# Moving the weight check's reloads from the GpSimd queue to the SyncE queue, and one check per block from behind a block's start to ahead of it

## Chip, core and metric

One core of a Trainium2 chip runs the whole program. The metric is the device time of one execution in microseconds. TensorE (PE) multiplies, VectorE (DVE) and ScalarE (ACT) work on the tiles, SyncE (SP) issues nearly all transfers, GpSimd (POOL) issues the rest. Each engine takes its own instructions in the order in which they are written, and semaphores tie the engines together.

## What is computed

```python
# a bidirectional decayed scan over time gives num and den per channel; its result is the input of the FFN
base = sigmoid(r) * (num / max(den, 1e-8))
h = einsum('bsd,fd->bsf', mix, W1)                 # W1: 4096 x 1024
a = gelu(clip(round(h / 0.1), qmin, qmax) * 0.1)
x = x + einsum('bsf,df->bsd', a, W2)               # W2: 1024 x 4096
```

x is 4 x 1024 x 1024 in float32. W1 and W2 hold only signed powers of two from 1/16 to 1, and zero.

## The kernel before

**Blocks.** The 4 x 1024 rows are cut into 8 blocks of 512 rows (`n` = 0 to 7). A block is a hidden stage (8 steps `s` of W1), with a first part of the output product laid into it, and an output stage (8 tiles `d` of W2). From block 1 on both use a scheme of seven products instead of eight on quarters of the matrices: `products_15`, `products_26`, `products_73` and `product_4` on PE for each step. While PE works on block n, ACT and DVE turn PE's results into the next operands and also prepare the input of block n+1, eight tiles of scan (`part(0..3, g)` on DVE, `tile_group(g)` on ACT). The operands of the next block are written by `convert` on DVE and `operands_hi` on ACT, in the output stage.

**Chain at a block's start.** PE runs `products_15(n, 0)`, 32 matmuls, and then waits in `products_26(n, 0)` for `s_seed`, which ACT gives with `seed(hid(n, 0))` (line 1092). DVE gives `s_u4` with `seed_u4` (line 1607) for `products_73`.

**The check.** The fast method is exact only if each weight is such a power of two times 64 in an int8. So 64 pieces of W1 and W2 of 512 KB, eight a block (`at` = 0 to 63), are read in float32 and compared. All pieces use one buffer, `chk_full`, and so form a chain: the load into `chk_full`, `check_i8(at)` on ACT (line 1180, writes int8), `check(at)` on DVE (line 1714, compares, gives `s_chk`), and only then the load of piece `at+1`. The buffer is also the upper half of the scratch `tq` in the first part of a block, so the first load of each block also waits for `s_glo`. Pieces 0 to 7 are loaded by SP (`load_check`, line 500), pieces 8 to 63 by POOL (line 700), whose queue has nothing else to do by then. For block n with `at` = 8n, pieces `at` and `at+1` are checked in the middle, `at+2` to `at+5` in the output stage, and the last two, `at+6` and `at+7`, at the start of block n+1; there ACT runs

```python
seed(hid(n, 0))
spill_p5(hid(n, 0))
check_i8(at - 2)
quantise11(n, 0)
seed(hid(n, 1))
spill_p5(hid(n, 1))
check_i8(at - 1)
```

**The orders.** Every engine's order is written out by hand in `chained_block` (ACT and DVE), in `ffn_block` (SP) and in the program of PE. SP's order mixes 410 loads of weights into a ring of eight slots (`ring_load`, line 438), the scan's inputs (`load_tile`, lines 452 and 453), residuals (`residual`, line 466) and stores (`store`, line 489); an entry that waits holds back all that follow it. At the end of the output stage ACT runs `tile_group(g0 + CT)`, the first scan tile of block n+2, between `operands_hi(n + 1, 2)` and `operands_hi(n + 1, 3)`; it takes the previous half's sum too if that tile is of a late half. DVE's share of that tile, `part(0, g0 + CT)`, stands ahead of `residual_sum(n, 7)`.

Of the kernel before, what the change touches and what calls it, by code (L numbers as in the profile page):

```python
# [38 lines left out]
def adaln_ffn_kernel(nc, x, fside, cond, w, u, w1, w2, out):  # L39
    B, HALVES, CT, _, T = x.shape  # L40
    TD = cond.shape[1]
    STEPS = w1.shape[0]
# [18 lines left out]
    with ExitStack() as ctx:  # L61
# [3 lines left out]
        def sem(name):  # L65
            return ctx.enter_context(nc.semaphore(name))
# [175 lines left out]
        s_res = [sem(f"s_res{k}") for k in range(2)]  # L242
        s_store = [sem(f"s_store{k}") for k in range(2)]
        s_chkload = sem("s_chkload")
        s_chkmore = sem("s_chkmore")
        s_chki8 = sem("s_chki8")
        s_chk = sem("s_chk")
        s_w2sum = sem("s_w2sum")
# [166 lines left out]
        def _(sp):  # L415
# [79 lines left out]
                sp.dma_start(out[n // 2, 1 - n % 2, d][:, H:T], y_out[:, 1, H:T]).then_inc(s_store[1], 16)  # L495

            def load_check(at):
                if at > 0:
                    sp.wait_ge(s_chk, at)
                sp.dma_start(chk_full[:, :], w1_full[at // 4 % STEPS].rearrange("p (i m) -> i p m", i=4)[at % 4]).then_inc(  # L500
                    s_chkload, 16)

            def store_sums(s):
# [60 lines left out]

            def ffn_block(n):
                nxt = n + 1 < BLOCKS
                g0 = CT * (n + 1)
                ring_load()
                if nxt:
                    load_tile(g0 + 1)  # L570
                ring_load()
                if n == 1:
                    load_check(LAST)
                for s in range(1, SPLIT + 1):
                    ring_load(3)
                    if s == 1:
                        store(n - 1, DT - 2)
                        store(n - 1, DT - 1)
                    if nxt and s == 2:
                        load_tile(g0 + 2)  # L580
                    if s == SPLIT:
                        for c in range(4):
                            load_quad(n, 0, c)
                    ring_load()
                ring_load(5)
                if nxt:
                    load_tile(g0 + 3)
                ring_load()
                store_quad(n, 0, 0)
                ring_load(3)  # L590
                load_quad(n, 1, 0)
                if nxt:
                    load_tile(g0 + 4)
                ring_load(2)
                store_quad(n, 0, 3)
                store_quad(n, 0, 1)
                ring_load(2)
                store_quad(n, 0, 2)
                load_quad(n, 1, 3)
                load_quad(n, 1, 1)  # L600
                store_quad(n, 1, 0)
                ring_load(2)
                load_quad(n, 1, 2)
                if nxt:
                    load_tile(g0 + 5)
                ring_load(3)
                store_quad(n, 1, 3)
                store_quad(n, 1, 1)
                ring_load(2)
                store_quad(n, 1, 2)  # L610
                if nxt:
                    load_tile(g0 + 6)
                ring_load(2)
                ring_load(4)
                residual(n, 0)
                residual(n, 1)
                if nxt:
                    load_tile(g0 + 7)
                ring_load(2)
                store(n, 0)  # L620
                residual(n, 2)
                ring_load(2)
                store(n, 1)
                residual(n, 3)
                ring_load(2)
                store(n, 2)
                residual(n, 4)
                if n + 2 < BLOCKS:
                    load_tile(g0 + CT)
                store(n, 3)  # L630
                residual(n, 5)
                ring_load()
                store(n, 4)
                residual(n, 6)
                ring_load()
                store(n, 5)
                residual(n, 7)
                ring_load(2)

            ffn_first()  # L640
# [37 lines left out]
        @block.gpsimd  # L678
        def _(pool):
            for s in range(STEPS):  # L680
                g = (0, 2, 1, 3, 4, 5, 6, 7)[s]
                pool.wait_ge(s_r[s % 2], 16 * (s // 2 + 1))
                pool.dma_start(w1_half[g], w1_full[g]).then_inc(s_w1cast[g], 16)
                if s % 2 == 1:
                    pool.dma_start(w2_half[s // 2], w2_full[s // 2]).then_inc(s_w2cast[s // 2], 16)
            for d in range(DT // 2, DT):
                pool.wait_ge(s_h0, FPS * (d - 1))
                pool.dma_start(w2_half[d], w2_full[d]).then_inc(s_w2cast[d], 16)
            for s in range(STEPS):
                pool.wait_ge(s_y, 2 + s)  # L690
                for r, h, k in ((WP1, 0, 0), (WP2, 0, 1), (WP4, 1, 1)):
                    g, pair = w1_pair(s, h)
                    pool.wait_ge(s_w1cast[g], 16)
                    pool.dma_start(w1s[s][:, r, :, :], w1_quads[g][:, pair, :, k, :]).then_inc(s_w1copy[s], 16)
            for at in range(DT, BLOCKS * DT):
                pool.wait_ge(s_chk, at)
                if at % DT == 0:
                    pool.wait_ge(s_glo, 4 * quad_unit(at // DT, SPLIT))
                full = w1_full if at < 4 * STEPS else w2_full
                pool.dma_start(chk_full[:, :], full[at // 4 % STEPS].rearrange("p (i m) -> i p m", i=4)[at % 4]).then_inc(  # L700
                    s_chkmore, 16)
            for d in range(DT):
                pool.wait_ge(s_w2cast[d], 16)
            for s in range(STEPS):
                pool.wait_ge(s_w1copy[s], 16 * 3)
# [292 lines left out]
        def _(act_e):  # L998
# [171 lines left out]

            def check_i8(at):
                n = at // DT
                if at < DT:
                    act_e.wait_ge(s_chkload, 16 * (at + 1))
                else:
                    act_e.wait_ge(s_chkmore, 16 * (at - DT + 1))
                act_e.wait_ge(s_gelu, half_of(n, SPLIT - 1 if n > 0 and at % DT < 2 else LAST, 1) + 1)
                if at > 0:
                    act_e.wait_ge(s_chk, at)
                sc.activation(chk_i8, chk_full[:, :], ACT.Copy, scale=W_SCALE).then_inc(s_chki8, 1)  # L1180
# [27 lines left out]
            def chained_block(n, nxt, g0, at):  # L1208
                seed(hid(n, 0))
                spill_p5(hid(n, 0))  # L1210
                check_i8(at - 2)
                quantise11(n, 0)
                seed(hid(n, 1))
                spill_p5(hid(n, 1))
# [82 lines left out]
                if nxt:  # L1297
                    reciprocal(g0 + 7, s_gate, g0 + 8)
                    operands_hi(n + 1, 2)
                    if n + 2 < BLOCKS:  # L1300
                        tile_group(g0 + CT)
                    operands_hi(n + 1, 3)
                check_i8(at + 5)
                if not nxt:
                    check_i8(at + 6)
                    check_i8(at + 7)

            hidden_block0(CT)
# [11 lines left out]
            reciprocal(CT + 7, s_gate, CT + 8)  # L1320
            check_i8(5)
            operands_hi(1, 3)
            tile_group(2 * CT)
            for n in range(1, BLOCKS):
                chained_block(n, n + 1 < BLOCKS, CT * (n + 1), DT * n)
# [40 lines left out]
        def _(dve):  # L1366
# [384 lines left out]
            def output_block0(g0):  # L1751
                weight_sums2(0)
                convert(1, 0)
                check(0)
                residual_sum(0, 0)
                part(3, g0 + 4)
                residual_sum(0, 1)
                part(0, g0 + 5)
                check(1)
                convert(1, 1)  # L1760
                weight_sums2(1)
                part(1, g0 + 5)
                residual_sum(0, 2)
                check(2)
                part(2, g0 + 5)
                part(3, g0 + 5)
                weight_sums2(2)
                residual_sum(0, 3)
                part(0, g0 + 6)
                check(3)  # L1770
                part(1, g0 + 6)
                part(2, g0 + 6)
                residual_sum(0, 4)
                part(3, g0 + 6)
                weight_sums2(3)
                part(0, g0 + 7)
                check(4)
                part(1, g0 + 7)
                residual_sum(0, 5)
                part(2, g0 + 7)  # L1780
                part(3, g0 + 7)
                convert(1, 2)
                divide(g0 + 7)
                check(5)
                convert(1, 3)
                residual_sum(0, 6)
                part(0, g0 + CT)
                residual_sum(0, 7)

            def chained_block(n, nxt, g0, at):  # L1790
                def mix(t, *parts):
                    if nxt:
                        for p in parts:
                            part(p, g0 + t)

                seed_u4(hid(n, 0))
                check(at - 2)
                mix(0, 1, 2)
                quantise22(n, 0)
                check(at - 1)  # L1800
# [93 lines left out]
                    convert(n + 1, 3)  # L1894
                    check(at + 5)
                residual_sum(n, 6)
                if n + 2 < BLOCKS:
                    part(0, g0 + CT)
                if nxt:
                    residual_sum(n, 7)  # L1900

            hidden_block0(CT)
# [142 lines left out]
```

## Time and profile before

| | |
|---|---|
| time, median of 3 runs | 1751.64 us (1750.86 to 1754.63) |
| the profiled execution | 1751.64 us, span 1749.8 us, mean granted clock 0.984 |
| PE busy | 1657.6 us, 95% of the span |
| DVE busy | 1292.3 us, 74% |
| ACT busy | 932.8 us, 53% |
| POOL busy | 54.2 us, 3% |

Busy time is the time in which an engine executes. The granted clock is the share of full speed (2.4 GHz) that TensorE's clock gate gave; 0.50 is 1.2 GHz. In a timeline a row is a run of like instructions: start in us, duration in us, engine, line, operation, tiles, number, and in brackets the idle time ahead of it with what ended it.

### The profile page before, as it was taken

What the parts mean: (1) busy time and instruction counts of PE and PEld (TensorE: products, weight loads), DVE (VectorE), ACT (ScalarE), POOL (GpSimd) and SP (SyncE); (2) the same over time, 40 slices, a digit from 0 to 9 for tenths busy, and PEclk for the clock granted to TensorE, in tenths of its full rate; (3) what the DMA queues carried; (4) which work ended last, traced back from release to release, by engine and by line L of the source; (5) the groups of instructions that cost most, each with busy time, mean ns of one, the idle gap of its engine ahead of it and who ended that gap; (6) DMA issues with size and microseconds to landing.
All of it is one profiled execution on the core that took longest, in us unless ns stands there. A gap on an engine that the chain in (4) does not pass through costs nothing. (4 is left out here: it accounts for less than half of the span.)

```text
span 1749.8 us, 30785 instructions
## 1 busy us (share of the span) xinstructions
PE 1657.6 (95%) x12258; PEld 1202.6 (69%) x12258; DVE 1292.3 (74%) x1787; ACT 932.8 (53%) x1450; POOL 54.2 (3%) x100
## 2 busy tenths in 40 slices
PE   1579999899999999999999999999999999999998
PEld 0124444688748886688847887588856888488874
DVE  8977876588697867888787886978778776855222
ACT  3357532574746646375656637377463755455140
POOL 0000020000000000000000000000000000000000
PEclk9689999999999999999999999999999999999999
DMA  9858885758566684758756684766847576466734
GB/s 246 196 151 236 290 297 195 245 198 291 171 219 206 217 271 139 261 181 278 234 184 211 202 265 147 251 212 234 269 151 242 185 261 221 162 200 192 230 121 157
DMA packets 153461, 376.97 MB, mean 215 GB/s; under 512 B 15328, under 2 KB 44256, under 8 KB 152800
## 3 DMA queue, kind: packets, MB, share of 16 engines
q1 hardware_dynamic: 142560, 322.50, 55.1%
q0 software_dynamic: 10752, 52.43, 11.5%
q8 instruction: 99, 1.62, 0.4%
q14 instruction: 50, 0.41, 0.1%
HBM read 347.61 MB, written 67.11 MB: 237 GB/s over the span
## 5 line engine op out<-in xcount | busy, mean ns | idle before, releaser
L748 PE MATMUL ps<-mo,w_ring 128*128 128x256 f16 x6272 | 696.9, 273 | 11.5 <-ACT ps L1092 6.4
L748 PEld LDWEIGHTS ps<-mo,w_ring 128*128 128x128 f16 x6272 | 613.6, 98 | 90.3 <-issue 14.3
L891 PE MATMUL ps<-act,w_ring 128*128 128x512 f16 x1760 | 383.3, 379 | 0.0
L811 PE MATMUL ps<-act,w_ring 128*128 128x256 f16 x3136 | 348.1, 273 | 0.0
L811 PEld LDWEIGHTS ps<-act,w_ring 128*128 128x128 f16 x3136 | 306.4, 98 | 36.0
L891 PEld LDWEIGHTS ps<-act,w_ring 128*128 128x128 f16 x1760 | 172.2, 98 | 203.2
L1651 DVE SCALAR_TENSOR_TENSOR act<-a,act 128x1024 f16<-128x1024 f32 x72 | 88.0, 1222 | 96.1 <-ACT act L1152 96.1
L1180 ACT ACTIVATE q<-tt 128x1024 int8<-128x1024 f32 x64 | 67.1, 1048 | 165.6 <-DMA tt<-in_w_dram 165.6
L1142 ACT ACTIVATE a<-q 128x1024 f32<-128x1024 int16 x128 | 135.3, 1057 | 16.2 <-DVE act L1651 11.1
L1092 ACT ACTIVATE ps<-ps 128x512 f32<-128x512 f32 x70 | 40.7, 581 | 157.5 <-PE ps L748 95.6
L1714 DVE SCALAR_TENSOR_TENSOR tt<-q,tt 128x1024 f32<-128x1024 int8 x64 | 78.1, 1221 | 51.3 <-ACT q L1180 51.0
L1607 DVE SCALAR_TENSOR_TENSOR ps<-sp,ps 128x512 f32<-128x512 f32 x70 | 48.5, 693 | 91.3 <-issue 39.5
L877 PE MATMUL ps<-act,w_ring 128*128 128x512 f16 x512 | 112.5, 383 | 3.3 <-DVE xy L1695 3.3
L725 PE MATMUL ps<-mo,w_ring 128*128 128x512 f16 x128 | 45.1, 532 | 70.5 <-DVE mo L1536 37.1
L877 PEld LDWEIGHTS ps<-act,w_ring 128*128 128x128 f16 x512 | 50.4, 99 | 65.2 <-issue 6.1
L725 PEld LDWEIGHTS ps<-mo,w_ring 128*128 128x128 f16 x128 | 16.0, 130 | 99.0 <-issue 54.6
L738 PE MATMUL ps<-mo,w_ring 128*128 128x512 f16 x384 | 83.0, 379 | 0.0
L1509 DVE SCALAR_TENSOR_TENSOR ND<-EE,bonus,ND 128x1024 f32<-128x1024 f32 x64 | 81.8, 1279 | 1.6
L1489 DVE TENSOR_TENSOR_SCAN ND<-decay,back,ND 128x512 f32<-128x512 f32 x64 | 81.9, 1280 | 0.6
L1493 DVE TENSOR_TENSOR_SCAN ND<-decay,back,ND 128x512 f32<-128x512 f32 x64 | 81.6, 1276 | 0.0
L1662 DVE TENSOR_TENSOR tt<-a 128x1024 f32<-128x1024 f32 x28 | 34.3, 1225 | 58.8 <-ACT a L1142 58.8
L1152 ACT ACTIVATE act<-a 128x1024 f16<-128x1024 f32 x72 | 75.9, 1054 | 1.4
(122 smaller groups left out, 1682.9 us busy)
## 6 DMA issues: line engine op xcount, KB each, us to landing
w_ring<-w1s SPq DMA_DIRECT2D x168, 512.0 KB, 4.3
w_ring<-w_half SPq DMA_DIRECT2D x130, 512.0 KB, 4.9
w_ring<-w2s SPq DMA_DIRECT2D x56, 512.0 KB, 4.9
tt<-in_w_dram POOLq DMA_DIRECT2D x56, 512.0 KB, 5.2
V<-in_fside_dram SPq DMA_DIRECT2D x64, 256.0 KB, 5.3
R<-in_x_dram SPq DMA_DIRECT2D x64, 256.0 KB, 5.4
w_half<-in_w_dram POOLq DMA_DIRECT2D x16, 1024.0 KB, 8.4
xy<-in_x_dram SPq DMA_DIRECT2D x64, 256.0 KB, 4.9
```

The costliest lines, as they stand in the source:

```text
L738: mm = pe.matmul(bank[4 * (s % 2) + j][:, :], w1_ring[:, k, f, c, :], mix0[:, c, p, :], start=(c == 0 and p == 0), stop=(c == CT - 1 and p ...
L748: mm = pe.matmul(dst[:, f, :], wp_ring[:, k, r, f, q, :], mo[:, op, q, p, :], start=(fresh and f == 0 and q == 0 and p == 0), stop=(q == K ...
L811: mm = pe.matmul(dst[:, i, :], wy_ring[:, k, i, 2 * s + j, :], ao[:, s, op, j, p, :], start=(fresh and i == 0 and s == 0 and j == 0 and p ...
L877: mm = pe.matmul(y_ps[y][:, :], w2_ring[:, k, f, :], act[:, FPS * s + j, p, :], start=(h == 0 and f == 0 and p == 0), stop=(h == 1 and f = ...
L891: mm = pe.matmul(bank[d][:, :], w2_ring[:, k, FPS * (s - SPLIT) + j, :], act[:, act_at(n, s) + j, p, :], start=(s == SPLIT and j == 0 and ...
L1142: sc.activation(a32[:, 2 * h:2 * h + 2, :], q16[:, s % 2, 2 * h:2 * h + 2, :], ACT.Gelu_apprx_tanh, scale=QSTEP).then_inc(s_gelu, 1)
L1152: sc.activation(act[:, f:f + 2, 0, :], a32[:, 2 * h:2 * h + 2, :], ACT.Copy, scale=ACT_SCALE).then_inc(s_ahi, 1)
L1489: v.tensor_tensor_scan(DEN[:, k, :][:, ::-1], dec(b, c), DEN[:, k, :][:, ::-1], back[:, k, 1:2], ALU.mult, ALU.add).then_inc(s_dbwd, 1)
L1493: v.tensor_tensor_scan(NUM[:, k, :][:, ::-1], dec(b, c), NUM[:, k, :][:, ::-1], back[:, k, 0:1], ALU.mult, ALU.add).then_inc(s_nbwd, 1)
L1509: v.scalar_tensor_tensor(out=ND[:, k, :, :], in0=EE[:, k, :, :], scalar=bonus[:, b, c:c + 1], in1=ND[:, k, :, :], op0=ALU.mult, op1=ALU.ad ...
L1651: v.scalar_tensor_tensor(out=act[:, f:f + 2, 1, :], in0=a32[:, 2 * h:2 * h + 2, :], scalar=ACT_SCALE, in1=act[:, f:f + 2, 0, :], op0=ALU.m ...
L1714: v.scalar_tensor_tensor(out=chk_full[:, :], in0=chk_i8, scalar=1.0 / W_SCALE, in1=chk_full[:, :], op0=ALU.mult, op1=ALU.not_equal, accum_ ...
```

## The change

- SP issues all 64 check loads. `load_check(at)` takes W2 for pieces from 32 on and, for the first piece of a block, the wait on `s_glo`. POOL's loop and the semaphore `s_chkmore` go.
- In SP's order of block n, `load_check` stands at eight places: piece `at-1` near the start, `at` and `at+1` in the middle, `at+2` to `at+6` in the output stage. Each waits for the check before it, and what follows it in the order waits too.
- Piece `at+6` is now checked at the end of block n: on ACT `check_i8(at+6)` follows `check_i8(at+5)`, ahead of the next block's first `seed`; on DVE `check(at+6)` comes before `residual_sum(n, 7)`.
- ACT's `tile_group(g0 + CT)` moves from before `operands_hi(n + 1, 3)` to behind `check_i8(at+6)`; DVE's `part(0, ...)` of that tile moves to the start of the next block, ahead of `seed_u4`.

```diff
@@ load_check, SP
             def load_check(at):
+                full = w1_full if at < 4 * STEPS else w2_full
                 if at > 0:
                     sp.wait_ge(s_chk, at)
-                sp.dma_start(chk_full[:, :], w1_full[at // 4 % STEPS].rearrange("p (i m) -> i p m", i=4)[at % 4]).then_inc(
+                if at % DT == 0 and at > 0:
+                    sp.wait_ge(s_glo, 4 * quad_unit(at // DT, SPLIT))
+                sp.dma_start(chk_full[:, :], full[at // 4 % STEPS].rearrange("p (i m) -> i p m", i=4)[at % 4]).then_inc(
                     s_chkload, 16)
@@ ffn_block, SP
-                if n == 1:
-                    load_check(LAST)
+                load_check(at - 1)
...
                 ring_load(5)
+                load_check(at)
...
                 load_quad(n, 1, 0)
+                load_check(at + 1)
...
                 store_quad(n, 1, 1)
+                load_check(at + 2)
...
                     load_tile(g0 + 7)
+                load_check(at + 3)
+                if not nxt:
+                    load_check(at + 4)
                 ring_load(2)
                 store(n, 0)
                 residual(n, 2)
                 ring_load(2)
                 store(n, 1)
                 residual(n, 3)
+                load_check(at + 4 if nxt else at + 5)
                 ring_load(2)
                 store(n, 2)
                 residual(n, 4)
                 if n + 2 < BLOCKS:
                     load_tile(g0 + CT)
+                if not nxt:
+                    load_check(at + 6)
                 store(n, 3)
                 residual(n, 5)
+                load_check(at + 5 if nxt else at + 7)
                 ring_load()
                 store(n, 4)
...
                 residual(n, 7)
+                if nxt:
+                    load_check(at + 6)
                 ring_load(2)
@@ POOL
-            for at in range(DT, BLOCKS * DT):
-                pool.wait_ge(s_chk, at)
...
-                    s_chkmore, 16)
@@ chained_block, ACT
                 spill_p5(hid(n, 0))
-                check_i8(at - 2)
                 quantise11(n, 0)
...
                     operands_hi(n + 1, 2)
-                    if n + 2 < BLOCKS:
-                        tile_group(g0 + CT)
                     operands_hi(n + 1, 3)
                 check_i8(at + 5)
+                check_i8(at + 6)
+                if n + 2 < BLOCKS:
+                    tile_group(g0 + CT)
                 if not nxt:
-                    check_i8(at + 6)
                     check_i8(at + 7)
...
                 operands_hi(1, 3)
+                check_i8(6)
                 tile_group(2 * CT)
@@ output_block0 and chained_block, DVE
                 residual_sum(0, 6)
-                part(0, g0 + CT)
+                check(6)
                 residual_sum(0, 7)
...
+                mix(0, 0)
                 seed_u4(hid(n, 0))
-                check(at - 2)
                 mix(0, 1, 2)
...
                 residual_sum(n, 6)
-                if n + 2 < BLOCKS:
-                    part(0, g0 + CT)
                 if nxt:
+                    check(at + 6)
                     residual_sum(n, 7)
```

## Rows read from the trace of the kernel before

**Rows 1.** The page: busy us, share of the span and instructions of each engine.
```profile
PE 1657.6 (95%) x12258; PEld 1202.6 (69%) x12258; DVE 1292.3 (74%) x1787; ACT 932.8 (53%) x1450; POOL 54.2 (3%) x100
```

**Rows 2.** Waits of PE: who was waited for, us in total, times, longest.
```profile
PE ps L748 <- ACT ps L1092: 6.4, 3, 4.4
PE ps L748 <- DVE q L1619: 4.5, 6, 0.9
```

**Rows 3.** Timeline of PE alone at the starts of blocks 1 and 6.
```profile
322.80 22.41 PE L748 MATMUL ps<-mo,w_ring 128*128 128x256 f16 x189 [4.37 <-ACT ps L1092]
...
1363.69 3.65 PE L748 MATMUL ps<-mo,w_ring 128*128 128x256 f16 x32 [1.79 <-ACT ps L1092]
```

**Rows 4.** Timeline, all engines, start of block 6.
```profile
1331.26 0.61 ACT L1025 ACTIVATE EE<-V 128x512 f32<-128x512 f32 x1
...
1333.01 0.19 ACT L1048 ACTIVATION_READ_ACCUMULATOR R<-R 128x1 f32 x1
...
1335.54 26.36 PE L748 MATMUL ps<-mo,w_ring 128*128 128x256 f16 x240
...
1337.00 1.22 DVE L1714 SCALAR_TENSOR_TENSOR tt<-q,tt 128x1024 f32<-128x1024 int8 x1
1337.49 0.58 ACT L1092 ACTIVATE ps<-ps 128x512 f32<-128x512 f32 x1 [0.72 <-PE ps L748]
...
1343.39 1.06 ACT L1180 ACTIVATE q<-tt 128x1024 int8<-128x1024 f32 x1 [3.56 <-DMA tt<-in_w_dram]
```

**Rows 5.** Timeline, start of block 5, and DVE's wait ahead of it.
```profile
1119.77 1.23 DVE L1714 SCALAR_TENSOR_TENSOR tt<-q,tt 128x1024 f32<-128x1024 int8 x1 [1.44 <-ACT q L1180]
...
1126.23 0.61 ACT L1021 ACTIVATE EKP<-VP 128x512 f32<-128x512 f32 x1
...
1129.11 0.19 ACT L1048 ACTIVATION_READ_ACCUMULATOR R<-R 128x1 f32 x1
...
1132.24 1.22 DVE L1714 SCALAR_TENSOR_TENSOR tt<-q,tt 128x1024 f32<-128x1024 int8 x1
1132.54 27.67 PE L748 MATMUL ps<-mo,w_ring 128*128 128x256 f16 x252
```

**Rows 6.** Timeline, start of block 7.
```profile
1538.96 1.22 DVE L1714 SCALAR_TENSOR_TENSOR tt<-q,tt 128x1024 f32<-128x1024 int8 x1
...
1540.54 21.67 PE L748 MATMUL ps<-mo,w_ring 128*128 128x256 f16 x197
...
1546.56 1.06 ACT L1180 ACTIVATE q<-tt 128x1024 int8<-128x1024 f32 x1 [1.73 <-DMA tt<-in_w_dram]
```

**Rows 7.** Issue to landing of the check loads: POOL's 56, then SP's 8.
```profile
DMA to landing us min/median/max: 4.1/5.2/6.9
DMA to landing us min/median/max: 4.0/5.1/10.5
```

**Rows 8.** Timeline: SP's last check load, from release to its reader.
```profile
329.91 0.08 DVE L1714 DVE_READ_ACCUMULATOR tt<-q,tt 128x1 f32 x1
...
334.02 1.06 ACT L1180 ACTIVATE q<-tt 128x1024 int8<-128x1024 f32 x1 [1.82 <-DMA tt<-in_w_dram]
```

**Rows 9.** Windows: stretch, length, PE busy (matmuls), granted clock, DMA share, GB/s.
```profile
322.80:326.00 3.20, 3.20 (x16) 0.50 1.03 400
...
105.90:115.60 9.70, 9.68 (x34) 0.73 0.18 58
```

**Rows 10.** Timeline of the output stage of block 5.
```profile
1314.15 0.37 SPq L466 DMA_DIRECT2D xy<-y_part  x1
...
1317.82 0.08 DVE L1714 DVE_READ_ACCUMULATOR tt<-q,tt 128x1 f32 x1
...
1325.94 0.69 DVE L1695 SCALAR_TENSOR_TENSOR xy<-ps,xy 128x512 f32<-128x512 f32 x1
```

**Rows 11.** Timeline of the end of the program.
```profile
1735.61 7.15 PE L907 MATMUL ps<-act,w_ring 128*128 128x256 f16 x64
...
1743.39 0.42 DVE L1703 SCALAR_TENSOR_TENSOR xy<-ps,xy 128x256 f32<-128x256 f32 x1 [1.46 <-DMA xy<-y_part]
```

More of the change, by code:

```diff
@@ L244, in adaln_ffn_kernel @@
         s_chkload = sem("s_chkload")
-        s_chkmore = sem("s_chkmore")
         s_chki8 = sem("s_chki8")
@@ L566, in ffn_block @@
                 nxt = n + 1 < BLOCKS
-                g0 = CT * (n + 1)
+                g0, at = CT * (n + 1), DT * n
                 ring_load()
@@ L694, in _ @@
                     pool.dma_start(w1s[s][:, r, :, :], w1_quads[g][:, pair, :, k, :]).then_inc(s_w1copy[s], 16)
-            for at in range(DT, BLOCKS * DT):
-                pool.wait_ge(s_chk, at)
[L697 to L700, printed above, removed]
-                    s_chkmore, 16)
             for d in range(DT):
@@ L1172, in check_i8 @@
                 n = at // DT
[L1173 to L1176, printed above, removed]
+                act_e.wait_ge(s_chkload, 16 * (at + 1))
                 act_e.wait_ge(s_gelu, half_of(n, SPLIT - 1 if n > 0 and at % DT < 2 else LAST, 1) + 1)
```

## Prediction

> **What bounds the kernel now.** I read the page first: PE is busy for 95% of the span and every other engine far less [rows 1], so only what makes PE wait, or makes it slower, counts. Then I asked what PE waited for. Its large waits lie in the first 115 us, where it is fed by the scan and by the first weights, and the change doesn't touch those. From block 1 on it waited 6.4 us in 3 gaps on ACT's `seed` and 4.5 us in 6 gaps on DVE's `quantise22` [rows 2]. Of these, 4.37 us are one gap at the start of block 1 that comes from a late scan input [rows 3]. So all other gaps together hold 6.4 - 4.37 + 4.5 = 6.5 us. This is nearly all that a better order in mid-program can give.
>
> Third, I read the timeline at each block's start, where the change does most, and asked there for three times: when PE begins `products_15(n, 0)`, when DVE ends the check `at+5` of the block before, and when ACT runs its next check.
>
> At block 6, PE begins at 1335.54. DVE's check of piece 45 ends at 1337.00 + 1.22 = 1338.2. The load of piece 46 can only go then, and ACT's `check_i8(46)` starts at 1343.39, after 3.56 us of idle on that load [rows 4]. That wait is long past the first `seed` (1337.49), which is why PE doesn't feel it before. PE needs that seed after its first 32 matmuls, at 26.36 / 240 = 0.11 us each 3.5 us, so at 1339.0.
>
> **Part 1: the first seed goes behind a load.** After the change ACT may give the seed only when `check_i8(at+6)` is done, and then `tile_group` of the next but one block comes ahead of it too. Behind the waiting `check_i8` on ACT stand the tile group, `seed` and `spill_p5`; for the seed waits PE, and for PE all. Nothing else of PE's can run in between, as its order is fixed. The cost of a block's start is
>
> lag of DVE's check behind PE's start + (release of the load to its reader) + `check_i8` + tile group + seed - 3.5.
>
> - Lag: block 6, 1338.2 - 1335.5 = 2.7 [rows 4]. Block 5, 1132.24 + 1.22 - 1132.54 = 0.9 [rows 5]. Block 7, 1538.96 + 1.22 - 1540.54 = -0.4 [rows 6]. The same two rows give 2.7 at block 2, 2.4 at block 4 (like 6) and 1.1 at block 3 (like 5).
> - Release to reader: with POOL 5.2 us at block 6 (1338.2 to 1343.39), 5.4 to 5.5 at 3 and 5, 4.6 at 2 and 4, and 6.4 at block 7 [rows 4, 6]. SP's last check load took 4.0 (329.99 to 334.02) [rows 8]; from issue to landing the medians are 5.2 for POOL and 5.1 for SP [rows 7]. I take 4.7, between the SP row and the mean of POOL's, since ring loads of 512 KB follow behind it in the same queue. Bounds 4.0 and 5.4.
> - `check_i8` 1.06, seed 0.6 [rows 4].
> - Tile group: 1331.26 to 1333.20 = 1.9 us where the tile is of an early half (blocks 2, 4, 6) [rows 4], 1126.23 to 1129.30 = 3.1 us where it is of a late half (3, 5) [rows 5], none at block 7.
>
> Blocks 2, 4, 6: 4.7 + 1.1 + 1.9 + 0.6 - 3.5 = 4.8, plus lags of 2.7, 2.4 and 2.7: 22.2. Blocks 3, 5: 6.0, plus 1.1 and 0.9: 14.0. Block 7: 2.9 - 0.4 = 2.5. Sum 38.7 us. Block 1 pays nothing: there the tile group waits for its scan input anyway, the seed comes at 322.1 (4.37 us late already), and piece 6 is loaded and checked by 314.
>
> The lag doesn't grow from block to block: in each output stage DVE and ACT wait for PE's last hidden products, so their work hangs on PE's present place and not on the last block.
>
> **Part 2: the clock.** A PE that stands 7 us comes back slower. After the 4.37 us gap of block 1 the granted clock was 0.50, the 1.2 GHz level, for 3.2 us [rows 9], which costs half of it, 1.6 us. After a gap of 6.6 us in the scan stage the 9.7 us that follow show 0.73, so 9.7 x 0.27 = 2.6 us lost [rows 9]. I take 2.1 us at five starts, 10.5 us, bounds 1.6 and 2.6; at block 7, with 2.5 us, nothing (bound 1.6). The Trainium skill (TensorE: Matmul & The Clock Gate, "Why this matters for your kernels") warns of idle gaps between bursts of matmuls, as they send the clock to its lower level. The trace agrees, with 0.50 behind the 4.37 us gap.
>
> **Part 3: what comes back in the first steps.** Now ACT waits a second time at `check_i8(47)`, and behind that stand the tile group, the gelus and `seed(2)`, late by 1.79 us at block 6 [rows 3]. With the change piece 47 is loaded as soon as PE ends `products_26(n, 0)`, without a seed_u4 and a check ahead of it (3 us earlier against PE), and the check that stood on DVE there is gone. The chain had been 0.2 to 1.8 us too late, so all later gaps of a block's start close: -6.5 us [rows 2, 3], bound 0.
>
> **Part 4: the output stage.** Each load is released without POOL's 0.3 us, and on ahead of SP's other work. Where DVE waited for it, it gains: 1.44 us at block 5's end [rows 5], the like at 3, 0.2 to 0.4 elsewhere. Against this, SP now stands in `load_check(at+4)` until DVE's third output check ends (1317.9), and the transfers behind it are late: the residual of tile 4 was issued at 1314.15 and is used at 1325.94 [rows 10]. It would now go at about 1319.7, behind 2 MB, which at the 400 GB/s of [rows 9] lands at some 1325 to 1326. Just in time, or up to 1 us late. I count -2 us for both together, bounds -4 and +6. The ring loads held back there have more than 15 us until PE needs them; I take 0. The same in mid-block: load `at+1` goes some 1 us later, and ACT idles for 6 us and more after it.
>
> **Part 5: the end.** The last checks are a chain of load, ACT, DVE, about 7.7 us a round, with the last residual behind it, so the last result waited 1.46 us for its data (1743.39), while PE ended at 1735.61 + 7.15 = 1742.8 [rows 11]. In SP's queue each round is at least 0.3 us shorter; PE becomes the end: -0.9 us.
>
> **Sum.** 38.7 + 10.5 - 6.5 - 2.0 - 0.9 = 39.8 us onto the profiled execution's 1751.6, which is also the median: 1791 us.
>
> **Rivals.**
> - *It gets faster, 1744 us.* If the last check load of a block were covered, only parts 3 and 5 would be left, 1751.6 - 7.4 = 1744. It decides at the point where DVE's check `at+5` ends early enough that load, check and tile group fit ahead of PE's 3.5 us. That asks for 7 us less at blocks 2 to 6, and the rows show DVE at work without a pause there. For it: 56 loads leave a queue with 0.3 us of delay at each. The Trainium skill (DMA: Bandwidth & Descriptors, "Issuing engine by pattern" and "Latency and other measured facts") calls the SyncE path generally faster, with about 0.6 us to the first byte against about 1 us. By its figures, as an estimate, each load gains 0.4 us, which would make the sum 2.4 us smaller over six starts. The trace agrees only in part: 5.1 against 5.2 us [rows 7].
> - *No change.* If ACT reached the check so late that the seed waited anyway. It doesn't: seed waited for PE, 0.72 us at block 6 [rows 4].
> - *The stall without the rest.* Load at 4.0 us, the clock at its cheapest, DVE at its best: 39.8 - 4.2 - 2.5 - 2.0 = 31, so 1783 us; if PE's clock didn't fall at all 1775 us.
> - *SP as the new brake.* Residuals late in each output stage by 2 us or more delay DVE's check `at+5` and with it each start: + 6 x 2 + 2 = 14, so 1805 us, more if a check load takes the 6.9 or 10.5 us seen as maxima [rows 7].
>
> **Numbers.** Forecast 80%, SP as the brake 8%, stall cheaper than 1779 4%, faster 5%, no change 3%. The forecast's own range adds the bounds: down 4.2 (load), 2.5 (clock), 2.0 (DVE), which seldom all come at once, and up 4.2 + 2.5 + 1.6 + 8. That gives 1779 to 1805. A change of 0.2% or 3.5 us is about what a measurement can tell from none. Slower 0.92, same 0.03, faster 0.05.
>
> **What would show it.** PE idles 6 to 8 us at the starts of blocks 2 to 6, 32 matmuls after the block begins, released by ACT line 1092, and 2 to 3 us at block 7; a clock of 0.5 behind each; ACT idle on the check load some 5 us right ahead of it; the gaps on `quantise22` gone; DVE's check `at+5` at the same distance from PE's start, give or take 1.5 us. The forecast is wrong if that distance shrinks by several us, if check loads by SP take over 6 us, or if PE waits for the ring.

## The result and the profile after

| | before | after |
|---|---|---|
| time, median | 1751.25 us (1750.47 to 1754.63, 4 runs) | 1791.87 us (1790.1 to 1793.43, 4 runs) |
| ratio to before | | 1.0228, 95% interval 1.021 to 1.0246 |
| profiled execution | 1751.64 us, span 1749.8 us | 1789.21 us, span 1786.9 us |
| mean granted clock | 0.984 | 0.978 |

The change costs 2.3%, 40.6 us at the medians and 37.1 us between the two profiled spans, which is what the ledger below accounts for.

The waits of PE (who waited for whom, us in total, times, longest) show where; they answer to [rows 2]:

```profile
PE ps L754 <- ACT ps L1098: 39.6, 7, 7.3
PE ps L883 <- DVE xy L1698: 3.4, 1, 3.4
PE ps L754 <- DVE xy L1698: 0.9, 1, 0.9
PE ps L754 <- DVE mo L1560: 0.5, 1, 0.5
```

Line 1098 is `seed`, line 754 the product matmuls. The waits on `quantise22` are gone. The timeline of PE alone shows one gap at each block's start and, but for 0.9 us and 0.5 us just before a block's first product and inside one, none elsewhere from block 1 on:

```profile
322.19 53.83 PE L754 MATMUL ps<-mo,w_ring 128*128 128x256 f16 x480 [4.37 <-ACT ps L1098]
532.80 54.33 PE L754 MATMUL ps<-mo,w_ring 128*128 128x256 f16 x480 [7.21 <-ACT ps L1098]
742.45 55.29 PE L754 MATMUL ps<-mo,w_ring 128*128 128x256 f16 x480 [5.75 <-ACT ps L1098]
955.58 54.56 PE L754 MATMUL ps<-mo,w_ring 128*128 128x256 f16 x480 [7.27 <-ACT ps L1098]
1165.06 53.93 PE L754 MATMUL ps<-mo,w_ring 128*128 128x256 f16 x480 [5.35 <-ACT ps L1098]
1375.54 54.49 PE L754 MATMUL ps<-mo,w_ring 128*128 128x256 f16 x480 [6.97 <-ACT ps L1098]
1582.28 52.56 PE L754 MATMUL ps<-mo,w_ring 128*128 128x256 f16 x480 [2.67 <-ACT ps L1098]
```

Two numbers of each row matter. The bracket is the gap: blocks 2 to 7 make 35.2 us. The second column is how long the same 480 matmuls took: 52.56 us at full clock (block 7), and 1.4 to 2.7 us more at blocks 2 to 6, in sum 9.8 us. The windows behind the gaps say that this is the clock (stretch, length, PE busy and its matmuls, granted clock, DMA share, GB/s). In the first 3.2 us behind the gap it was 0.50 at blocks 2, 3, 4 and 6 and 0.55 at block 5, much as behind block 1's gap in [rows 9]:

```profile
532.80:540.00 7.20, 7.20 (x50) 0.75 0.22 70
742.40:750.00 7.60, 7.55 (x45) 0.63 0.12 39
1582.20:1590.00 7.80, 7.72 (x71) 1.00 0.51 183
```

The start of block 6, all engines, answers to [rows 4]:

```profile
1364.92 3.66 PE L754 MATMUL ps<-mo,w_ring 128*128 128x256 f16 x32
1365.56 1.04 ACT L1183 ACTIVATE q<-tt 128x1024 int8<-128x1024 f32 x1
1366.82 1.22 DVE L1717 SCALAR_TENSOR_TENSOR tt<-q,tt 128x1024 f32<-128x1024 int8 x1
1368.08 0.33 SPq L502 DMA_DIRECT2D tt<-in_w_dram  x1
1372.03 1.06 ACT L1183 ACTIVATE q<-tt 128x1024 int8<-128x1024 f32 x1 [5.43 <-DMA tt<-in_w_dram]
1372.99 0.61 ACT L1031 ACTIVATE EE<-V 128x512 f32<-128x512 f32 x1
...
1374.82 0.57 ACT L1098 ACTIVATE ps<-ps 128x512 f32<-128x512 f32 x1
...
1375.54 4.71 PE L754 MATMUL ps<-mo,w_ring 128*128 128x256 f16 x24 [6.97 <-ACT ps L1098]
```

Read from the bottom: PE waits for the seed (1374.82), that for the tile group (from 1372.99), that for `check_i8` (1372.03), that for the load, which SP issues 0.04 us after DVE's check ends (1366.82 + 1.22). ACT itself stood 5.43 us idle. From the check's end to the reader's start pass 4.0 us, against 5.2 us through POOL at this place before.

**Ledger between the two spans.** Gaps at the starts of blocks 2 to 7 +35.2; slow matmuls behind them +9.8; the 480 matmuls behind block 1's gap lose 1.3 us instead of 1.6, -0.4; the old gaps of 6.46 us gone and 0.54 us of new ones, -5.9; the end from PE's last matmul (1773.85 + 7.15 = 1781.0) to the span's end 5.9 us instead of 7.0, -1.1; block 1 begins 0.6 us earlier (314.16 instead of 314.77), -0.6. Sum +37.0, measured +37.1.

### The profile page after: what moved, and what is told of

Same layout as the page of the kernel before. It is cut to its first block and busy times, and to the rows that moved or that the text cites. A ratio compares the mean times of both kernels' runs of the same rounds, so it can differ in the third digit from the quotient of the medians.

```text
span 1786.9 us, 30785 instructions
## 1 busy us (share of the span) xinstructions
PE 1667.1 (93%) x12258; PEld 1207.4 (68%) x12258; DVE 1292.8 (72%) x1787; ACT 934.3 (52%) x1450; POOL 24.7 (1%) x44
## 5 line engine op out<-in xcount | busy, mean ns | idle before, releaser
L754 PE MATMUL ps<-mo,w_ring 128*128 128x256 f16 x6272 | 706.4, 275 | 41.1 <-ACT ps L1098 39.6
L1098 ACT ACTIVATE ps<-ps 128x512 f32<-128x512 f32 x70 | 40.6, 581 | 156.6 <-PE ps L754 100.4
```

Of the source, the lines that this page charges most:

```text
L754: mm = pe.matmul(dst[:, f, :], wp_ring[:, k, r, f, q, :], mo[:, op, q, p, :], start=(fresh and f == 0 and q == 0 and p == 0), stop=(q == K ...
```

## The experiments

Each ratio is to the kernel before, timed on the same chip. Where a run is compared with the changed kernel, the medians can be of different chips; on these the kernel before took 1749.7 to 1751.4 us.

**1. The queue alone.** SP's order and loads are those of the changed kernel; ACT and DVE have their orders of before.

```diff
 # ACT, order of before
                 spill_p5(hid(n, 0))
+                check_i8(at - 2)
                 quantise11(n, 0)
...
                     operands_hi(n + 1, 2)
+                    if n + 2 < BLOCKS:
+                        tile_group(g0 + CT)
                     operands_hi(n + 1, 3)
                 check_i8(at + 5)
-                check_i8(at + 6)
-                if n + 2 < BLOCKS:
-                    tile_group(g0 + CT)
 # DVE, order of before: check(at - 2) behind seed_u4, part(0, g0 + CT) ahead of residual_sum(n, 7)
```

> All 64 check loads in SP's order as in the change, but every check on ACT and DVE at its old place, and the tile groups too. Theory (the order costs, the queue doesn't): no gap behind the first seed of a block, the gaps of before stay, the end is about 1 us shorter; 1749 to 1752 us. Rival (SP as the brake: what stands behind a waiting check load in SP's order is late and delays PE): above 1757 us, with PE waiting for the ring or for work of DVE that waited for a residual.

1751.21 us, ratio 0.9997 (0.9987 to 1.0007). Between this kernel and the one before there is no difference that its 12 runs can tell, and PE's gaps are those of before, in sum:

```profile
PE ps L754 <- ACT ps L1098: 7.6, 3, 4.4
PE ps L754 <- DVE q L1622: 3.9, 6, 0.9
```

11.5 us here against 6.4 + 4.5 = 10.9 in [rows 2]. So in this order SP is no brake, and the faster release isn't worth anything measurable either.

**2. The order alone.** POOL's loads, ACT's and DVE's orders of the change.

```diff
 # the changed kernel, POOL and check_i8 as before
+            for at in range(DT, BLOCKS * DT):
+                pool.wait_ge(s_chk, at)
+                if at % DT == 0:
+                    pool.wait_ge(s_glo, 4 * quad_unit(at // DT, SPLIT))
+                full = w1_full if at < 4 * STEPS else w2_full
...
+                    s_chkmore, 16)
```

> The new order of the checks and of the tile group on ACT and DVE, with POOL's loads as before. Theory: all of the cost is here, and each start pays some 0.3 us more than in the changed kernel, as POOL releases each load later, so 1790 to 1797 us with about 37 us of gaps behind ACT's first seed. Rival (a good part of the cost comes from SP's queue): 1770 to 1785 us.

1800.72 us, ratio 1.0283 (1.0268 to 1.0298): all of the cost is in the order, and more than that. The time lies 9 us above the changed kernel, and above the 1790 to 1797 us that were expected. PE's gaps on `seed` grow to 46.2 us from 39.6. The start of block 6 is the worst of them:

```profile
1369.82 1.22 DVE L1714 SCALAR_TENSOR_TENSOR tt<-q,tt 128x1024 f32<-128x1024 int8 x1
...
1371.35 0.53 POOL L700 DMA_DIRECT2D tt<-in_w_dram  x1 [11.66 <-DVE tt L1714]
...
1378.29 1.06 ACT L1180 ACTIVATE q<-tt 128x1024 int8<-128x1024 f32 x1 [8.69 <-DMA tt<-in_w_dram]
```

7.2 us from the check's end to the reader, of them 0.3 ahead of the issue and 6.9 to the landing, where SP's loads needed 4.0 in all. Over the six starts it is 5.1 to 7.2 us, in sum 35.4 against 24.4 us with SP. Of these 11 us 5.7 come back, because DVE's check ends earlier behind PE's start than in the changed kernel (6.5 us in sum instead of 12.2; see part 4 below). So the queue is worth nothing while its loads are covered, and about 9 us (by the medians) once they lie on PE's path. Why POOL's load takes longer there was not tried by itself and stays open; other transfers were under way in both kernels.

**3. The tile group ahead of the check.**

```diff
 # changed kernel, ACT
-                check_i8(at + 6)
                 if n + 2 < BLOCKS:
                     tile_group(g0 + CT)
+                check_i8(at + 6)
```

> The changed kernel with ACT's tile group of the next but one block ahead of the check of piece at+6 instead of behind it. Theory: the tile group then runs while the load is under way, and the gaps at blocks 2 to 6 shrink by its length, 1.9 us at 2, 4 and 6 and 3.1 us at 3 and 5, 12 us in all, and the clock costs up to 3 us less: 1776 to 1781 us. Rival (the seed waits for the load alone and the tile group is hidden): 1790 us or more.

1775.07 us, ratio 1.0143 (1.0128 to 1.0158), 1 us below the expected range. It is 17 us less than the changed kernel at the medians and 15.6 between the profiled spans. The gaps at blocks 2 to 7 are 5.52, 2.81, 5.46, 2.50, 5.05 and 2.89 us, in sum 24.2 us: 11.0 us less, for 12 us expected. So the tile group was on the path. Another 4.3 us is the clock: the 480 matmuls behind each gap lose 5.5 us in sum instead of 9.8, and nothing behind the three gaps under 3 us:

```profile
737.38 52.56 PE L754 MATMUL ps<-mo,w_ring 128*128 128x256 f16 x480 [2.81 <-ACT ps L1098]
...
946.03 54.76 PE L754 MATMUL ps<-mo,w_ring 128*128 128x256 f16 x480 [5.46 <-ACT ps L1098]
...
1152.86 52.56 PE L754 MATMUL ps<-mo,w_ring 128*128 128x256 f16 x480 [2.50 <-ACT ps L1098]
```

**4. Without the load.** This kernel leaves out the loads of piece `at+6` in blocks 1 to 6; those six pieces of the weights are not checked. `check_i8` still runs at its place, on what lies in the buffer, and counts six loads fewer.

```diff
 # changed kernel, SP
                 residual(n, 7)
-                if nxt:
-                    load_check(at + 6)
                 ring_load(2)
```

> The changed kernel without the load of piece at+6 in blocks 1 to 6, six loads in all; ACT and DVE run the check of it on what the check before left in the buffer. Theory: each start loses the 4.0 us from the check's end to the reader's start, so the gaps shrink from 35 us to about 13 us (3.2 at blocks 2, 4 and 6, 1.5 at 3 and 5, none at 7), and part of the clock's 9.8 us goes too: 1760 to 1766 us. Rival (the gaps come from ACT's own work, not from the load): above 1780 us.

1760.42 us, ratio 1.0056 (1.0042 to 1.0071), 31 us less than the changed kernel (29 between the profiled spans). The gaps at blocks 2 to 6 are 3.29, 1.43, 3.45, 1.53 and 3.12 us, 12.8 us in sum, none at block 7: 22.4 us less, 22.6 were expected. One load of 4 us on the path of each start is two thirds of the gaps.

**5. PE kept at work in the gap.**

```diff
 # changed kernel, PE, products_15
                 bank_free(n, s, q)
+                if s == 0 and 2 <= n < BLOCKS - 1:
+                    for _ in range(4 if n % 2 == 0 else 3):
+                        product(halves[at], k, 0, B11, True, lambda q: ready + 3 * q + 1)
                 product(halves[at], k, 0, B11, True,
```

> The changed kernel, in which PE repeats the first product of a block (16 matmuls) four times more at blocks 2, 4 and 6 and three times more at 3 and 5, before it signals it: 288 matmuls, 31 us of work more, laid into the gaps; the output is the same. Theory: the gaps' length is set by ACT and not by PE, so the fill costs nothing, and PE's clock doesn't fall behind it, which gives back most of the 9.8 us that the first 480 matmuls of these blocks took longer: 1781 to 1785 us, gaps at blocks 2 to 6 under 1 us each, granted clock 1.00 behind them. Rival (the slow matmuls behind the gap have another cause, or the fill pushes the rest): 1790 us or more.

1784.0 us, ratio 1.0193 (1.0173 to 1.0213), where the changed kernel has 1.0228: 288 matmuls more, and the program is 6 us (by the ratios) to 8 us (by the medians) faster. The intervals of the two ratios still touch, at 1.021; between the profiled spans it is 6.0 us, and they account for it: 9.8 us of slow matmuls gone, 3.6 us of new losses at blocks 1 and 7. The start of block 2:

```profile
524.47 10.64 PE L754 MATMUL ps<-mo,w_ring 128*128 128x256 f16 x96
535.27 52.56 PE L754 MATMUL ps<-mo,w_ring 128*128 128x256 f16 x480 [0.16 <-ACT ps L1101]
```

The window behind it, columns as above:

```profile
535.27:542.50 7.23, 7.22 (x67) 1.00 0.78 251
```

96 instead of 32 matmuls ahead of the seed, a gap of 0.16 instead of 7.21 us, and the next 480 at full speed, with a granted clock of 1.00. No gap longer than 0.6 us is left at blocks 2 to 6. The slow matmuls were the clock, and the seed doesn't come later for PE's extra work.

**6. The other way: both checks of the start into mid-block.** POOL's loads. Pieces `at-2` to `at+1` are checked between the first part's end and the fifth hidden step, nothing at the block's start.

```diff
 # kernel before, ACT (DVE, POOL's range and the waits on s_chk likewise)
                 spill_p5(hid(n, 0))
-                check_i8(at - 2)
...
                 spill_p5(hid(n, 1))
-                check_i8(at - 1)
...
-                check_i8(at)
+                check_i8(at - 2)
                 spill_p5(part_y(n, 1))
                 if nxt:
                     tile_group_between(g0 + 3)
-                check_i8(at + 1)
+                check_i8(at - 1)
+                check_i8(at)
                 seed(hid(n, SPLIT + 1))
                 spill_p5(hid(n, SPLIT + 1))
                 if nxt:
                     tile_group(g0 + 4)
+                check_i8(at + 1)
                 quantise11(n, SPLIT + 1)
 # SP no longer loads pieces 6 and 7
-                    if d < LAST - 1:
+                    if d < LAST - 2:
                         load_check(d + 1)
```

> The kernel before with POOL's loads, in which the two checks at a block's start move the other way, into the middle of the block: pieces at-2 to at+1 are all checked between the last quarter of the hidden products of the first part and the fifth hidden step, where ACT idled 9 and 5 us. Theory: the 6.5 us of gaps at the blocks' starts come from these two checks and close: 1744 to 1747 us. Rival (the gaps at the start come from the tile group and the gelus and not from the checks): 1750 to 1752 us; or the four checks in a row are late for the fifth step and open new gaps: above 1752 us.

1735.41 us, ratio 0.9916 (0.99 to 0.9932): faster than both kernels, and 9 us below the expected range. PE's waits in the whole program:

```profile
PE ps L723 <- DVE mo L1536: 71.3, 7, 33.3
PE ps L875 <- DVE xy L1695: 3.4, 1, 3.4
```

The first row is the scan stage, the second lies before block 1. From there on PE has no gap at all, that of 4.4 us at block 1 included, which the expectation had left in place. Run 7 asks for its cause.

**7. Only pieces 6 and 7 by POOL.** SP no longer stands in `load_check(6)`, nor in that of piece 7 in block 1; the checks stay.

```diff
 # kernel before, SP
-                    if d < LAST - 1:
+                    if d < LAST - 2:
                         load_check(d + 1)
 # POOL
-            for at in range(DT, BLOCKS * DT):
+            for at in range(DT - 2, BLOCKS * DT):
                 pool.wait_ge(s_chk, at)
```

> The kernel before with one difference: pieces 6 and 7 are loaded by POOL like all later ones, so SP no longer stands in the load of piece 6 until the check of piece 5 ends. All checks stay at their places. Theory: the scan input that the first tile group of block 2 waits for (issued at 311.6, landed at 318.9) is issued up to 12 us earlier, as in the kernel with the checks in mid-block; the gap of 4.4 us at block 1's start and some 1.6 us of slow clock behind it go, the gaps at later starts stay: 1744 to 1747 us, ratio about 0.9970. Rival (the check of piece 6 itself holds the start of block 1, or another wait takes the gap's place): within 1.5 us of before.

1745.97 us, ratio 0.9963 (0.9949 to 0.9976). The scan input (VP) and what follows it in SP's order were issued at

```profile
298.34 0.43 SPq L445 DMA_DIRECT2D VP<-in_fside_dram  x1
298.82 1.38 SPq L452 DMA_DIRECT2D V<-in_fside_dram  x1
```

and not behind the check load as before:

```profile
307.88 0.33 SPq L500 DMA_DIRECT2D tt<-in_w_dram  x1
...
311.62 0.50 SPq L445 DMA_DIRECT2D VP<-in_fside_dram  x1
...
318.94 0.63 ACT L1021 ACTIVATE EKP<-VP 128x512 f32<-128x512 f32 x1 [8.47 <-DMA VP<-in_fside_dram]
```

The gap of 4.37 us behind it [rows 3] is gone. One check load whose wait stood in SP's order ahead of other loads cost the kernel before about 5 us. With it the ledger of run 6 closes between its profiled span (1733.4) and that of before (1749.8): gaps -11.6, slow matmuls of line 748 -3.1 (696.9 to 693.8 us), the scan stage, which the edit leaves alone, -2.0 in this execution, in sum -16.7 for -16.4.

**8. DVE's order alone.** The changed kernel with ACT's order of before.

```diff
 # changed kernel; ACT as in experiment 1, DVE unchanged:
                 residual_sum(n, 6)
                 if nxt:
                     check(at + 6)
                     residual_sum(n, 7)
```

> The changed kernel with ACT's order of before: the first seed and spill stand ahead of the check of piece at+6 and the tile group is back at its old place; DVE's new order stays, with the check of piece at+6 ahead of the last residual sum of the block. Theory: the seed is no longer held, but PE's second step of the block needs that last residual sum, and DVE gives it only after load (4.0 us), ACT (1.06) and check (1.2): gaps of about 3 us at blocks 2, 4 and 6 and under 1 us at the rest, on PE's wait for DVE's residual sum: 1755 to 1763 us. Rival (only ACT's order costs): 1750 to 1752 us.

1763.43 us, ratio 1.0058 (1.0041 to 1.0076), 0.4 us above the 1755 to 1763 us that were expected. The waits of PE:

```profile
PE ps L754 <- DVE xy L1698: 12.5, 7, 3.4
PE ps L754 <- ACT ps L1098: 4.4, 1, 4.4
PE ps L754 <- DVE q L1622: 1.8, 2, 0.9
```

The change thus has two brakes one behind the other: with ACT's freed, PE stops 32 matmuls (3.5 us) further on, at `products_15(n, 1)`, for the last residual sum, which DVE gives only after load and check: 3.35, 3.44 and 2.97 us at blocks 2, 4 and 6, about 0.6 at 3, 5 and 7. In the changed kernel the longer wait hides the shorter. ACT's new order with DVE's of before was not run.

## Why the prediction was right, and where its terms were off

- **What bounds the kernel; the 6.5 us that can come back.** Right: PE at work or waiting explains both spans, and those gaps closed. Of the kernel before, though, 6.5 us was not all that a better order could give. I had called the gap of 4.37 us at block 1 a late scan input and left it; runs 6 and 7 show it to be SP's standing in a check load.
- **Part 1, the seed behind the load.** The mechanism is shown: by the chain at block 6, by run 4 (load), run 3 (tile group) and run 1 (nothing without the order). The sum was 38.7 us, measured 35.2. From the check's end to its reader I took 4.7 us; it was 4.0 at five starts, the lower bound, and 4.5 at block 3, in sum 3.8 us less. The lag (next point) was 2.9 us more. The rest, some 2.5 us less, is 1.2 us at block 4, where PE's first 32 matmuls with the gap of 0.5 us in them took 4.6 us instead of 3.7, and 0.2 to 0.3 us at each other start. The gaps at blocks 3 and 5, 5.75 and 5.35 us, fell short of the 7.1 and 6.9 us of the sum and of the 6 to 8 us named as a sign.
- **The lag** (DVE's check `at+5` behind PE's start). Expected the same as before or less; it was 3.4, 0.3, 4.5, 0.4, 3.1 and 0.6 us at blocks 2 to 7, 12.2 us in sum for 9.3 before, so 2.9 us more. At block 4 it grew by 2.1 us, more than the 1.5 us that the prediction allowed.
- **Part 2, the clock.** 10.5 us expected, 9.8 measured in the profiled execution, and with the gaps filled, run 5 loses none of it at blocks 2 to 6. That the lost clock cost 2 us at each start was right only as a mean.
- **Part 3, the gaps.** -6.5 us expected, and all of them closed.
- **Part 4, the output stage.** Here the sign was wrong: -2 us expected, and the lag grew instead. The cause that I had named and weighed as "just in time, or up to 1 us late" weighed more. Block 4 shows it:

```profile
927.95 2.20 SPq L465 DMA_DIRECT2D xy<-y_part  x1
...
933.09 1.22 DVE L1717 SCALAR_TENSOR_TENSOR tt<-q,tt 128x1024 f32<-128x1024 int8 x1 [0.63 <-ACT q L1183]
...
935.84 0.69 DVE L1698 SCALAR_TENSOR_TENSOR xy<-ps,xy 128x512 f32<-128x512 f32 x1 [1.52 <-DMA xy<-y_part]
```

The residual that SP issued some 12 us ahead of its use before [rows 10] goes here 8 us ahead, behind the check load, two ring loads and a store, and DVE waits 1.52 us for it. Ahead of blocks 2, 5, 6 and 7 this wait is 0.87, 1.17, 0.90 and 1.44 us; in the kernel before and in run 2, where POOL loads, there is none. At blocks 3 and 5, where DVE had waited for the check load [rows 5], the lag shrank all the same, by 0.8 and 0.5 us; at block 7 it grew by 1.0. What the queue does to the lag is the difference to run 2, which has the same order on ACT and DVE and POOL's loads: 6.5 us in sum there, 12.2 here. The order by itself made the lag shorter by 2.8 us, and SP's queue made it longer by 5.7. Run 1 has the same SP order, the same waits (0.8 to 1.6 us ahead of each block) and no loss, since there the lag doesn't lie on PE's path.
- **Part 5, the end.** -0.9 us expected, -1.1 measured. The rounds of the last checks shrank from about 7.7 us to 6.2 to 7.6 us, and the last result waits for PE:

```profile
1770.80 1.06 ACT L1183 ACTIVATE q<-tt 128x1024 int8<-128x1024 f32 x1 [5.67 <-DMA tt<-in_w_dram]
...
1773.85 7.15 PE L913 MATMUL ps<-act,w_ring 128*128 128x256 f16 x64
...
1781.04 0.42 DVE L1709 SCALAR_TENSOR_TENSOR xy<-ps,xy 128x256 f32<-128x256 f32 x1 [2.97 <-PE ps L913]
```

- **The sum.** 1791 forecast, 1791.9 measured. This is closer than the terms deserve: the load was put 4 us too high and the lag 5 us too low (2 us less expected, 2.9 more measured), and the profiled execution to which the terms belong was 1789.2. The range doesn't come out of its bounds either: 8.7 us down and 16.3 up from 1791.4 give 1783 to 1808 us, not 1779 to 1805.
- **The rivals.** The faster case needed a cover that no block's start had. That of no change needed a seed that waits for something else, but 35.2 us of gaps were on the seed behind the load. The cheaper stall was right about the load of 4.0 us, but not about the clock and the lag. SP as the brake is refuted as the cause by run 1, but it's there in small (5.7 us of lag against run 2, and 5 us at block 1 in the kernel before). On the side of the queue the Trainium skill (DMA: Bandwidth & Descriptors, "Issuing engine by pattern") calls SyncE's path generally faster; the runs agree where a load is on the path (1791.9 against 1800.7 us) and show no difference where it isn't (1751.2 against 1751.4 us).

## What to carry to other kernels

A check of a load put ahead of the instruction that starts the next stage cost here nearly the whole latency of the load (22.4 us of gaps for six loads of 4.0 to 4.5 us), and with either queue: ask of each moved wait what is queued behind it on its engine, and for each engine that got a new order by itself, as a second brake may stand behind the first. Background work belongs where its engines already idle in the middle of a stage, and not at the seam where they hand over; here that gave 0.8%, together with two loads that left SP's queue (which alone gave 0.4% in run 7), where the seam cost 2.3%. And an entry that waits in a shared transfer queue should wait for nothing that the entries behind it don't need as well.

## What the hardware showed that was not expected

Above some 2 us, the loss of clock behind a gap has little to do with the gap's length. The same 480 matmuls took 52.56 us at full clock, and more by 1.8 us after 7.21, 2.7 after 5.75, 2.0 after 7.27, 1.4 after 5.35 us in the changed kernel, and in run 2 by 1.4 us after the longest gap of all, 9.48 us. After gaps of 2 to 3.5 us it was nothing or the full amount: in run 4 nothing after 3.29 us and 2.6 us after 3.45 us, and 1.6 us after 2.48 us in run 5, where the changed kernel lost nothing after 2.67 us. In run 7 the 272 matmuls behind a gap of 2.05 us took 31.52 us, where without a gap they take 29.86.

```profile
528.66 52.56 PE L752 MATMUL ps<-mo,w_ring 128*128 128x256 f16 x480 [3.29 <-ACT ps L1096]
...
937.93 55.16 PE L752 MATMUL ps<-mo,w_ring 128*128 128x256 f16 x480 [3.45 <-ACT ps L1096]
```

In the runs here a start costs its gap plus 0 to 2.8 us (the most is behind the 4.69 us at block 1 in run 2). What decides between nothing and the full amount is open.
